# Gated cross attention: batch 0's probabilities are all turned in DRAM, and both gate weight products move behind the scores

## The diff under test

All four tiles of batch 0 are turned by `flip` and through DRAM, and the identity and the transposes on TensorE are gone. Both `gate_weights` products stand behind the scores; the remainders of `wg2` are GpSimd's, ahead of those of x of batch 1, and the remainders of ctx of batch 0 stand behind those. The load of the transposed ctx of batch 0 is issued ahead of that of `wg2`. ScalarE and VectorE take their work of batch 0 in a matching order.

```diff
...
         eps = sb("eps", [P, 1])
         warm = sb("warm", [P, 512], BF16)
...
         prob_ready = sem("prob_ready")
         pt_hi_done = sem("pt_hi_done")
...
         stored = [sem(f"stored{i}") for i in range(len(LAST_PIECES))]
         warm_done = sem("warm_done")
...
-            def trips(b, h):
-                return b if h == 0 else b - 1
-
             def store_blocks(b, h):
-                sp.wait_ge(flip_done, PAIR if b == 0 else TN * b - PAIR + PAIR * (h + 1))
-                if trips(b, h) > 0:
-                    sp.wait_ge(moved_loaded[h], 16 * trips(b, h))
+                sp.wait_ge(flip_done, TN * b + PAIR * (h + 1))
+                if b > 0:
+                    sp.wait_ge(moved_loaded[h], 16 * b)
                 for q in range(QN):
...
             def load_moved(b, h):
-                sp.wait_ge(blocks_stored[h], 16 * QN * (trips(b, h) + 1))
+                sp.wait_ge(blocks_stored[h], 16 * QN * (b + 1))
                 if b > 0:
...
                 sp.dma_start(wgt_raw[:, k, :], w_gate_t[:, k, :]).then_inc(wg1_loaded[k], 16)
+            load_ctxt(0)
             for i in range(2):
...
                 sp.dma_start(wgt_raw[:, ks, :], w_gate_t[:, ks, :]).then_inc(wg2_loaded[i], 16)
-            load_ctxt(0)
             load_ctx(0)
...
             load_ctx(1)
-            store_blocks(0, 0)
-            load_moved(0, 0)
+            for h in range(TN // PAIR):
+                store_blocks(0, h)
+                load_moved(0, h)
             sp.dma_start(bias[:, :], b_gate.partition_broadcast(P)).then_inc(bias_loaded, 16)
...
         def _(pool):
-            nc.gpsimd.memset(ident[:, :], 0.0).then_inc(zero_done, 1)
             nc.gpsimd.memset(minus_half[:, :], -0.5).then_inc(consts_done, 1)
             nc.gpsimd.memset(eps[:, :], EPS).then_inc(consts_done, 1)
-            pool.wait_ge(zero_done, 1)
-            nc.gpsimd.affine_select(out=ident[:, :], in_=ident[:, :], compare_op=ALU.not_equal, fill=1.0,
-                                    base=0, pattern=[[-1, P]], channel_multiplier=1).then_inc(ident_done, 1)
...
             remainders_of_ctxt(0)
-            remainders_of_ctx(0)
+            for k in range(KD):
+                pool.wait_ge(wg2_hi_done, k + 1)
+                remainder(wg2_lo[:, k, :], wgt_raw[:, KD + k, :], wg2_hi[:, k, :], wg2_ready, 1)
             pool.wait_ge(consts_done, 2)
             remainders_of_xt(1)
+            remainders_of_ctx(0)
             remainders_of_ctxt(1)
...
                 nc.scalar.activation(wg1_hi[:, k, :], wgt_raw[:, k, :], ACT.Copy).then_inc(wg1_hi_done, 1)
-            for k in range(KD):
-                act.wait_ge(wg2_loaded[k // 2], 16)
-                nc.scalar.activation(wg2_hi[:, k, :], wgt_raw[:, KD + k, :], ACT.Copy).then_inc(wg2_hi_done, 1)
+            def wg2_first_parts():
+                for k in range(KD):
+                    act.wait_ge(wg2_loaded[k // 2], 16)
+                    nc.scalar.activation(wg2_hi[:, k, :], wgt_raw[:, KD + k, :], ACT.Copy).then_inc(wg2_hi_done, 1)
...
-            def pt_first_part_from_bank(n):
-                act.wait_ge(pt_done, n - PAIR + 1)
-                nc.scalar.activation(pt_hi[:, :, n * P:(n + 1) * P],
-                                     tile_banks[0][n][:, :].rearrange("p (m j) -> p m j", j=P), ACT.Copy)\
-                    .then_inc(pt_hi_done, 1)
-
             def pt_first_part(b, n):
-                act.wait_ge(moved_loaded[n // PAIR], 16 * (b + 1 if n < PAIR else b))
+                act.wait_ge(moved_loaded[n // PAIR], 16 * (b + 1))
                 nc.scalar.activation(in_tile_order(pt_hi, n), moved[:, n // PAIR, :, n % PAIR], ACT.Copy)\
...
                 xw_first_part(0, e)
+            wg2_first_parts()
             ctx_first_parts(0)
-            wgm_first_part(0)
             for n in range(TN):
                 exponentials(0, n)
-            wgm_first_part(1)
+            for e in range(KE):
+                wgm_first_part(e)
             xt_first_parts(1, range(KD))
-            ctxt_first_parts(1)
+            for n in range(TN):
+                pt_first_part(0, n)
             act.wait_ge(wmt_loaded, 16)
...
                     .then_inc(wmt_hi_done, 1)
-            for n in range(PAIR, TN):
-                pt_first_part_from_bank(n)
-            for n in range(PAIR):
-                pt_first_part(0, n)
+            ctxt_first_parts(1)
             for e in range(KE):
...
-            def transposes(b, n):
-                pe.wait_ge(prob_ready, TN * b + n + 1)
-                for m in range(KM):
-                    ms = slice(m * P, (m + 1) * P)
-                    last = nc.tensor.transpose(tile_banks[b][n][:, ms], prob[:, n, ms], ident[:, :])
-                last.then_inc(pt_done, 1)
-
             def attend_ctx(b):
...
             first_products()
-            gate_weights(0)
             all_scores(0)
-            gate_weights(1)
+            for e in range(KE):
+                gate_weights(e)
             gate_x(0, 2)
             gate_x(0, 3)
-            pe.wait_ge(ident_done, 1)
-            for n in range(PAIR, TN):
-                transposes(0, n)
             xw(1)
...
-            for k in range(KD):
-                dve.wait_ge(wg2_hi_done, k + 1)
-                remainder(wg2_lo[:, k, :], wgt_raw[:, KD + k, :], wg2_hi[:, k, :], wg2_ready)
-
             def wgm_remainder(e):
...
                 dve.wait_ge(prob_ready, TN * b + n + 1)
-                before = b if h == 0 else b - 1
-                if before > 0:
-                    dve.wait_ge(blocks_stored[h], 16 * QN * before)
+                if b > 0:
+                    dve.wait_ge(blocks_stored[h], 16 * QN * b)
                 nc.vector.transpose(flipped[:, h, :, n % PAIR].rearrange("p c s i -> p s c i"),
...
-            def pt_remainder_from_bank(n):
-                dve.wait_ge(pt_hi_done, n - PAIR + 1)
-                ns = slice(n * P, (n + 1) * P)
-                remainder(pt_lo[:, :, ns], tile_banks[0][n][:, :].rearrange("p (m j) -> p m j", j=P),
-                          pt_hi[:, :, ns], pt_ready)
-
             def pt_remainder(b, n):
-                dve.wait_ge(pt_hi_done, TN * b + (n + PAIR if b == 0 else n) + 1)
+                dve.wait_ge(pt_hi_done, TN * b + n + 1)
                 remainder(in_tile_order(pt_lo, n), moved[:, n // PAIR, :, n % PAIR], in_tile_order(pt_hi, n), pt_ready)
...
                 xw_remainder(0, e)
-            wgm_remainder(0)
             row_max(0, 0)
...
             normalise(0, 2)
+            flip(0, 2)
+            wgm_remainder(0)
             normalise(0, 3)
+            flip(0, 3)
             wgm_remainder(1)
+            for n in range(TN):
+                pt_remainder(0, n)
             for e in range(KE):
...
                                                op1=ALU.subtract).then_inc(wmt_ready, 1)
-            for n in range(PAIR, TN):
-                pt_remainder_from_bank(n)
-            for n in range(PAIR):
-                pt_remainder(0, n)
             for e in range(KE):
```

More of the change, by code:

```diff
@@ L112, in bass_gated_cross_attention @@
         eps = sb("eps", [P, 1])
-        ident = sb("ident", [P, P])
         warm = sb("warm", [P, 512], BF16)
@@ L166, in bass_gated_cross_attention @@
         prob_ready = sem("prob_ready")
-        pt_done = sem("pt_done")
         pt_hi_done = sem("pt_hi_done")
@@ L189, in bass_gated_cross_attention @@
         stored = [sem(f"stored{i}") for i in range(len(LAST_PIECES))]
-        zero_done = sem("zero_done")
-        ident_done = sem("ident_done")
         warm_done = sem("warm_done")
```

## The computation

```python
def _rmsnorm(x, w):
    var = jnp.mean(jnp.square(x), axis=-1, keepdims=True)
    return x * jax.lax.rsqrt(var + EPS) * w

# x: (4, 512, 512), ctx_1024: (4, 512, 256), W_mem: (512, 256), W_gate: (512, 1024), all float32
memory_proj = jnp.einsum('bme,de->bmd', memory, W_mem)
scores = jnp.einsum('bnd,bmd->bnm', hidden_states, memory_proj) / jnp.sqrt(jnp.float32(D))
attn = jax.nn.softmax(scores, axis=-1)
memory_context = jnp.einsum('bnm,bmd->bnd', attn, memory_proj)
gate_input = jnp.concatenate([hidden_states, memory_context], axis=-1)
gate = jax.nn.sigmoid(jnp.einsum('bnf,df->bnd', gate_input, W_gate) + b_gate)
return _rmsnorm(hidden_states + gate * memory_context, norm_w)
```

## The kernel as it stood

| what | value |
|---|---|
| device time, median of 3 runs | 172.85 us (172.66 to 172.88) |
| profiled execution: its own time / its span | 172.8 us / 171.0 us |
| TensorE matmul busy | 163.8 us, 96% of the span |
| VectorE / ScalarE / GpSimd busy | 101.9 / 77.7 / 70.2 us |
| share of TensorE in the chain that ended last | 88% |
| load of one half of the turned blocks (512 KB), issue to landing, median of 7 | 3.9 us |
| ScalarE's two first parts of turned tiles, from 35.02 us | 1.16 us |
| VectorE's subtraction of 128x512 with GpSimd idle | 0.69 us |

### One profiled run, no edit

How to read it: one execution, slowest core, us unless ns; L and a number is a source line. 1 busy time by engine, 2 the same in 40 slices (tenths; PEclk the granted TensorE clock), 3 DMA queues, 4 the chain that set the end, 5 groups by cost and what they waited for, 6 DMA issues and landing times.

```text
span 171.0 us, 2114 instructions
## 1 busy us (share of the span) xinstructions
PE 163.8 (96%) x738; PEld 133.9 (78%) x738; DVE 101.9 (60%) x175; ACT 77.7 (45%) x163; POOL 70.2 (41%) x79
## 2 busy tenths in 40 slices
PE   7999999999999999999999999999999999999960
PEld 2578888888888888888888888888888888888960
DVE  0568669493379967411389979012299888025792
ACT  3567856761591265415651476015160573113641
POOL 1000831990197296604930498505000593003831
PEclk9999999999999999999999999999999999999997
DMA  3999772589122796464303855340004666510041
GB/s 106 291 358 416 306 242 55 182 246 424 79 83 60 266 310 206 184 202 170 123 0 95 213 185 201 127 166 0 0 0 108 167 222 245 187 58 2 4 184 61
DMA packets 13643, 27.93 MB, mean 163 GB/s; under 512 B 1344, under 2 KB 5696, under 8 KB 13248
## 3 DMA queue, kind: packets, MB, share of 16 engines
q1 hardware_dynamic: 13488, 27.66, 48.3%
q10 hardware_dynamic: 144, 0.13, 0.2%
HBM read 19.92 MB, written 7.86 MB: 162 GB/s over the span
## 4 chain that ended last, share of the span: by engine, by line
PE 88%; DMA 2%; DVE 2%; POOL 2%; issue 2%; ACT 2%; POOLq 0%; DVEq 0%; ACTq 0%
PE work L547 15%; PE work L545 15%; PE work L546 15%; PE gate L547 12%; PE gate L545 12%; PE gate L546 12%; DMA xt_raw<-x_t_dram 2%; PE work L564 1%; PE work L569 1%; PE work L574 1%; PE gate L585 1%; PE gate L590 1%; PE gate L581 1%; DVE v L816 1%; POOL rstd L337 1%
## 5 line engine op out<-in xcount | busy, mean ns | idle before, releaser
L328 POOL TENSOR_TENSOR rows<-v,rows 128x512 f32<-128x512 f32 x11 | 14.2, 1294 | 43.0 <-DVE v L816 42.9
L547 PE MATMUL gate<-wg_hi,xt_lo 128*128 128x512 f32 (+1 forms) x60 | 22.5, 375 | 0.0
L546 PE MATMUL gate<-wg_lo,xt_hi 128*128 128x512 f32 (+1 forms) x60 | 22.5, 375 | 0.0
L545 PE MATMUL gate<-wg_hi,xt_hi 128*128 128x512 f32 (+1 forms) x60 | 22.5, 375 | 0.0
L765 DVE TENSOR_TENSOR ct_lo<-work,ct_hi 128x512 fp32r<-128x512 f32 x8 | 5.5, 691 | 27.4 <-ACT ct_hi L466 27.4
L310 POOL TENSOR_TENSOR ctxt_lo<-ctxt_raw,ctxt_hi 128x512 fp32r<-128x512 f32 x8 | 13.2, 1667 | 18.2 <-ACT ctxt_hi L402 18.2
L425 ACT ACTIVATE z<-z 128x512 f32<-128x512 f32 (+1 forms) x17 | 10.1, 602 | 20.8 <-DVE z L808 20.8
L310 POOL TENSOR_TENSOR ctx_lo<-ctx_raw,ctx_hi 128x512 fp32r<-128x512 f32 x8 | 10.2, 1289 | 22.9 <-ACT ctx_hi L411 22.9
L310 POOL TENSOR_TENSOR xt_lo<-xt_raw,xt_hi 128x512 fp32r<-128x512 f32 x12 | 16.0, 1367 | 6.6 <-ACT xt_hi L420 6.5
L466 ACT ACTIVATE ct_hi<-work 128x512 fp32r<-128x512 f32 x8 | 4.8, 598 | 29.8 <-PE work L547 29.8
L449 ACT ACTIVATE prob<-work,neg_max 128x512 f32<-128x512 f32 x16 | 10.9, 686 | 10.0 <-DVE neg_max L792 10.0
(11 more groups left out here) (95 smaller groups left out, 394.2 us busy)
## 6 DMA issues: line engine op xcount, KB each, us to landing
rows<-x_dram SPq DMA_DIRECT2D x4, 1024.0 KB, 5.9
out_dram<-rows SPq DMA_DIRECT2D x15, 256.0 KB, 2.1
blocks<-raw_then_blocks SPq DMA_DIRECT2D x28, 128.0 KB, 2.3
raw_then_blocks<-blocks SPq DMA_DIRECT2D x7, 512.0 KB, 3.9
xt_raw<-x_t_dram SPq DMA_DIRECT2D x3, 1024.0 KB, 7.2
ctxt_raw<-ctx_t_dram SPq DMA_DIRECT2D x4, 512.0 KB, 5.1
ctx_raw<-ctx_dram SPq DMA_DIRECT2D x4, 512.0 KB, 3.4
xt_raw<-x_t_dram SPq DMA_DIRECT2D x4, 256.0 KB, 5.4
```

What stands on the lines that cost most here:

```text
L328: nc.gpsimd.tensor_tensor(rows[:, n, cols], v[:, n % 2, cols], rows[:, n, cols], ALU.add)\
L545: nc.tensor.matmul(bank, w_hi, m_hi, start=start, stop=False)
L546: nc.tensor.matmul(bank, w_hi, m_lo, start=False, stop=False)
L547: return nc.tensor.matmul(bank, w_lo, m_hi, start=False, stop=stop)
```

## Timing with the edit

New time over old: 1.0919, so slower.

| what | before | after |
|---|---|---|
| device time, median | 172.68 us | 188.81 us (187.78 to 188.90, 5 runs) |
| ratio to before, 95% interval | 1 | 1.0919 (1.0902 to 1.0937) |
| profiled execution: its own time / its span | 172.8 / 171.0 us | 187.78 / 186.0 us |
| TensorE matmul busy | 163.8 us | 164.9 us |
| `attend_ctx(0)`, the product that reads the turned probabilities of batch 0, starts | 39.67 us | 52.72 us |

What follows compares the result with a forecast made beforehand. The prediction took TensorE to set the time, with `attend_ctx(0)` held up by SyncE's queue: 172.85 us before, plus 12.1 us late start, plus 1.7 us slow restart, gave 186.7 us, range 183.5 to 189.5.

Steps and rivals of the forecast that it cites:

- the start of the trips: SyncE's queue: the stores of the first half of batch 0's turned blocks go out at 37.8 us.
- the trips themselves: DRAM, one behind the other: first stores 37.8, load about 41.9; second stores 42.3, load about 46.3, landed near 50 us.
- the slow restart: TensorE behind its gap of some 13 us: slow matmuls, as at the start from rest, cost 1.7 us.
- a wait at the head of SyncE's queue: `load_ctx(1)`, ahead of the first `store_blocks`, waits for batch 0's ctx remainders, until about 37.4 us.
- GpSimd ends the ctx remainders at 37.4 us: GpSimd: x of batch 1 runs from 29.3 to 34.8 us, then ctx of batch 0 adds 2.5 us.
- `attend_ctx(0)` starts 12.1 us late: TensorE: `attend_ctx(0)` starts at about 52.0 instead of 39.84 us.
- Nothing is won back behind it: TensorE is full behind `attend_ctx(0)`, so the 12.1 us of delay stay in the total.
- The sum: Whole kernel: 172.85 + 12.1 + 1.7 = 186.7 us.
- The transposes give 0.88 us: TensorE: taking out the eight transposes shortens the path by 0.88 us; `attend_ctx(0)` could start at about 39.0 us.
- the forecast's rival: SyncE isn't held by the ctx load, both trips end before 39 us, only the transposes count: 172.0 us; chance 2%.

## Review

### Why the prediction was right

The prediction gave 186.7 us (183.5 to 189.5) for 188.81 us measured. Its mechanism held: a load that waits at the head of SyncE's queue holds up the stores of the turned probabilities, and TensorE stands still for 14.1 us. Of its steps in time, the start of the trips was forecast 0.8 us too late, the trips themselves 1.7 us too short, and the slow restart 0.15 us too short; that the first two partly cancel is luck.

- *The cause is a wait at the head of SyncE's queue.* Right, and the main cause. The load of ctx of batch 1 waits for the ctx remainders of batch 0, which the change puts behind those of x of batch 1, and the stores of the turned blocks stand behind that load. The first half was turned at 24.94 us and went out at 36.97 us. With only that load moved behind the way of the turned blocks through DRAM the kernel took 172.8 us instead of 188.8; with only GpSimd's remainders of ctx put ahead of those of x again, 174.5 us.
- *What the Trainium skill says on it.* "DMA: Bandwidth & Descriptors", in "Anatomy of one DMA — SWDGE (gpsimd) path", says that a semaphore wait takes place on the issuing sequencer ahead of dispatch, and not in the DMA engines. The section is on GpSimd's queue; for SyncE's queue this trace agrees: four stores whose own wait was met at 24.94 us were issued only at 36.97 us, 0.38 us after the load ahead of them.
- *GpSimd ends the ctx remainders at 37.4 us.* They ended at 36.57 us, 0.8 earlier: ScalarE took up the second gate weight product at 27.76 us instead of 28.07, so GpSimd started 0.3 us earlier, and the four remainders of x took 5.04 us instead of 5.48.
- *A trip (four stores of one half to DRAM, and the load that waits for them) takes 3.6 us from first store to load, about 4.1 with the ctx load beside it, and the second 4.0.* This is the step that was mis-sized. The two trips took 5.03 us (36.97 to 42.00) and 4.74 us (42.38 to 47.12), 1.7 us more than forecast in all. With the ctx load out of the way the first took 3.61 us, the forecast's figure without company; the second, beside the load of the first half, 4.85 us. Taking the stores of both halves ahead of both loads brought `attend_ctx(0)` forward by only 0.68 us, since the second load then took 6.21 us to land.
- *`attend_ctx(0)` starts 12.1 us late.* It was 13.05 us (39.67 to 52.72). The two points above make 0.8 us of the difference, and 0.17 us come from the starting point: the forecast counted from 39.84 us, the end of `xw(1)` in the chain of waits.
- *TensorE restarts slowly, 1.7 us.* Measured 1.85 us in the profiled execution: nine matmuls 0.43 us apart instead of 0.23, at a granted clock of 0.50. With matmuls on zeros in most of the hole the clock stayed at 1.00, the nine took 2.16 instead of 3.89 us, and the kernel took 185.9 us instead of 188.8. The Trainium skill, "TensorE: Matmul & The Clock Gate", "What's actually happening", says that the clock has two levels, 1.2 and 2.4 GHz, and that idleness brings the lower one; this case agrees with 0.50 in the hole and 1.00 ahead of it.
- *Nothing is won back behind it.* Right: the bias sum of batch 0, the first step on VectorE's timeline behind the next batch's flips, moved from 56.77 to 71.71 us, by 14.94 us, and the span grew by 15.0.
- *The sum.* 13.05 and 1.85 us make 14.9 us, the profiled execution's 15.0. The other executions have spans 0.9 to 1.0 us longer, and so has the median. Their mean granted clock (0.956 and 0.957) is no lower than that of the profiled one (0.955), which does not speak for a longer slow stretch or a longer hole; where this 1.0 us lies stays open.
- *The transposes give 0.88 us.* They are gone, and the last product of `xw(1)` starts at 38.22 us instead of 39.45, but that is not seen in the result. With the ctx load moved behind the trips that product starts at 38.41 us, and `attend_ctx(0)` only at 39.57, 0.10 us ahead of before, as TensorE now waits 0.8 us for the last tile from DRAM. The second load had landed by 37.5 us there, which is the forecast's rival (both trips done before 39 us); it was priced at 172.0 us, and the kernel took 172.8 against 172.7 us, 1.0015 times before (1.0001 to 1.0029). So the rest of the change gains nothing, and costs 0.3% at most.

### What to carry to other kernels

A load that waits for a buffer holds up everything behind it in its queue: when work is put later on one engine, look up which queue's wait it ends, and what stands behind that wait. Here the order of GpSimd's remainders alone cost 14.3 us (188.8 against 174.5 us with ctx ahead of x), though GpSimd stood idle for 7 us ahead of them. The load itself was in no hurry: issued behind the trips, at 37.68 us instead of 22.85 in the kernel before, it left the kernel at 172.8 us. Where a wait is moved, see what else it guarded: behind the moved ctx load the trips needed a wait of their own for the second gate weights' remainders, whose source they overwrite.

### What the runs showed of the hardware

- A hole of 14.1 us on TensorE cost 1.85 us more through the clock, which was granted at 0.50 in its second half; holes of 0.8 and 2.2 us left the granted clock at 1.00.
- A normalisation of 128x512 on VectorE that started in a subtraction of GpSimd's took 1.21 us instead of 0.49 us, and ended 0.28 us behind it. One that started 0.11 us ahead of such a subtraction took 0.49 us, and the subtraction 1.53 instead of 1.29 us.
- Four stores of 128 KB and the load that depends on them: from first store to load 3.61 us alone, 4.29 to 5.03 us with a load of 512 KB just ahead of them, 4.72 to 4.86 us with one beside them.
